# One normalisation of each layer moved to GpSimd, and half 0's tree entry moved ahead of half 1's last expert product

## The diff under test

In the layers, half 1's second subtraction and its two multiplications go from VectorE to GpSimd, with a semaphore of their own (`xn_late`); the multiplications wait until half 0's denominator is done. TensorE turns those rows before half 0's attention output instead of behind it, ScalarE applies scale and offset before the GELU instead of behind it, the queries are projected and mapped ahead of the keys, and the fillers are spread anew. VectorE multiplies half 0's first normalisation behind half 1's queries. Ahead of the trees, half 1's gated sum is cut into parts in later steps, half 0's node scores and decisions stand ahead of half 1's last output product, ScalarE makes the high part of the trees' input, VectorE the low part of half 1's, GpSimd that of half 0's, and the first tree products are ordered by half.

```diff
@@ -355,6 +355,10 @@
...
             return l * 4 + (2 * n + h + 1)
+
+        def rows_count(l, h, n, part):
+
+            return l * 6 + (4 * n + 2 * h + part + 5)
...
@@ -605,7 +609,16 @@
...
                 if l > 0:
+                    pool.wait_ge(S_["var"], norm_count(l - 1, 1, 1) + 2)
+                    own.step(nc.gpsimd.tensor_tensor(yt[:, 1], yt[:, 1], spread(mv[:, 1, :, 0], D), ALU.subtract))
                     root(norm_count(l - 1, 1, 1) + 2, 1)
+                    own.sync()
+                    pool.wait_ge(S_["rstd"], norm_count(l - 1, 1, 1) + 2)
+                    pool.wait_ge(S_["f_den"], l * 2 + 1)
+                    for part in range(2):
+                        tiles = slice(part * (TILES // 2), (part + 1) * (TILES // 2))
+                        nc.gpsimd.tensor_tensor(xn[:, 1, tiles, :], yt[:, 1, tiles, :], spread(rstd[:, 1, tiles], D), ALU.mult
+                                                ).then_inc(S_["xn_late"], 1)
                 for h, n in ((0, 0), (1, 0), (0, 1)):
...
@@ -613,7 +626,7 @@
...
                         pool.wait_ge(S_["ld_g"], 16 * (4 + L2S + TYPES))
-                    pool.wait_ge(S_["xn"], l * 8 + 4 + 6)
+                    pool.wait_ge(S_["xn"], rows_count(l, 0, 1, 1))
                     split(arena[:, f].rearrange("p a n -> p (a n)"), lambda part: w_part(f, part), "g_w")
...
@@ -627,9 +640,8 @@
...
                 split_tree_out(t)
-            for h in HALVES:
-                pool.wait_ge(S_["g_out"], h + 1)
-                split(cf[:, h], lambda part: (xn_r, xf_r)[part][:, h], "h_xl")
+            pool.wait_ge(S_["g_xf"], 3)
+            nc.gpsimd.tensor_tensor(xf_r[:, 0], cf[:, 0], xn_r[:, 0], ALU.subtract).then_inc(S_["h_xl"], 1)
...
@@ -774,12 +786,9 @@
...
-                if h == 0:
-                    keys()
                 act.wait_ge(S_["f_q"], l * 2 + (h + 1))
                 nc.scalar.activation(z(h, 4), ps[h][:, 0, :], ACT.Exp, bias=col(V_BQ, s)).then_inc(S_["f_qe"], 1)
-                if h == 1:
-                    keys()
+                keys()
...
@@ -815,9 +824,9 @@
...
                 ratio(l, 0)
-                gelu_o(l, 0)
                 if not first:
                     affine(l - 1, 1, 1 - s, 1)
+                gelu_o(l, 0)
                 feature_maps(l, 1, s)
...
@@ -849,12 +858,20 @@
...
                     copy(x_part(1, 0), ps[1][:, 2, :], "g_xf")
+                if step == 22:
+                    tree_high(0)
+
+            def tree_high(h):
+
+                act.wait_ge(S_["g_out"], h + 1)
+                copy(xn_r[:, h], cf[:, h], "g_xf")
             experts("g", L2S + TYPES, L2S, enter_goal)
-
-
-            def leaf_number(t):
-                for h in HALVES:
+            tree_high(1)
+
+
+            def leaf_number(t, halves=HALVES):
+                for h in halves:
                     act.wait_ge(S_["h_lb"], 2 * t + h + 1)
...
@@ -871,8 +888,8 @@
...
                                          bias=cols[:, R_LEAF + n:R_LEAF + n + 1]).then_inc(S_["h_relu"], 1)
-                    if n == 0 and h == 1:
-                        leaf_number(0)
+                    if n == 0:
+                        leaf_number(0, (h,))
                     if h == 0:
...
@@ -1117,7 +1134,7 @@
...
-            def experts(k, n_ffns, shares, coef, second, enter):
+            def experts(k, n_ffns, shares, coef, second, enter, by_parts=False):
                 order = Order(LAG[k], n_ffns)
...
@@ -1196,9 +1213,21 @@
...
                         last_share(0)
-                    if step == both + 4:
+                    if step == both + 4 and not by_parts:
                         late_share(1)
+                    if step == both + 5 and by_parts:
+                        gated(1)
+                    if step == both + 6 and by_parts:
+                        share(1, late)
+                    if step == both + 7 and by_parts:
+                        own.link(V.tensor_tensor(z(1, shares), z(1, shares), z(1, shares - 1), ALU.add))
+                        decisions(0)
                 last_share(1)
+
+            def decisions(h):
+                dve.wait_ge(S_["h_sc"], h + 1)
+                V.tensor_scalar(dec[:, h], ps[h][0:TREES * LEAVES, 3, :], node_bias[:, 0:1], 0.0, ALU.add, ALU.is_ge
+                                ).then_inc(S_["h_dec"], 1)
...
@@ -1298,19 +1327,14 @@
...
                     moments(1, own.n)
-                    centred = centred_rows(l - 1, 1, 1)
-                k_done = keys(l, 0)
-                less = queries_less(l, 0)
-                summed = key_sums(0, k_done)
-                queries(0, s, less)
-                denominator(l, 0, summed)
+                queries(0, s, queries_less(l, 0))
+                denominator(l, 0, key_sums(0, keys(l, 0)))
                 weighted_values(l, 0, s)
-                if not first:
-                    scale(l - 1, 1, 1, centred)
                 sums(l, 0, 0)
                 moments(0, own.n)
-                scale(l, 0, 0, centred_after_root(l, 0, 0))
+                centred = centred_after_root(l, 0, 0)
                 queries(1, s, queries_less(l, 1))
+                scale(l, 0, 0, centred)
                 denominator(l, 1, key_sums(1, keys(l, 1)))
...
@@ -1326,7 +1350,7 @@
...
             lead = own.n
-            per += lead + TILES + 1
+            per += lead + TILES
             with dve.Fori(0, LAYERS // 2 - 1) as it:
...
@@ -1359,17 +1383,20 @@
...
             dve.wait_ge(S_["ld_g"], 16 * (4 + L2S + TYPES))
-            experts("g", L2S + TYPES, L2S, type_mask, gate2b, enter_goal)
-
-
-            for h in HALVES:
-                dve.wait_ge(S_["h_sc"], h + 1)
-                V.tensor_scalar(dec[:, h], ps[h][0:TREES * LEAVES, 3, :], node_bias[:, 0:1], 0.0, ALU.add, ALU.is_ge
-                                ).then_inc(S_["h_dec"], 1)
-            for h in HALVES:
+            experts("g", L2S + TYPES, L2S, type_mask, gate2b, enter_goal, by_parts=True)
+
+
+            def selection(h):
                 dve.wait_ge(S_["h_cnt"], h + 1)
...
                                 ALU.is_equal).then_inc(S_["h_stc"], 1)
+
+            selection(0)
+            dve.wait_ge(S_["g_xf"], 4)
+            dve.wait_ge(S_["g_out"], 2)
+            V.tensor_tensor(xf_r[:, 1], cf[:, 1], xn_r[:, 1], ALU.subtract).then_inc(S_["g_xl"], 1)
+            decisions(1)
+            selection(1)
             def final_scores(h):
...
@@ -1765,9 +1792,12 @@
...
-            def turns(l, h, n):
+            def turns(l, h, n, late=False):
                 for part in range(2):
-                    pe.wait_ge(S_["xn"], l * 8 + (4 * n + 2 * h + part + 5))
+                    if late:
+                        pe.wait_ge(S_["xn_late"], l * 2 + (part + 1))
+                    else:
+                        pe.wait_ge(S_["xn"], rows_count(l, h, n, part))
                     for i in range(part * (TILES // 2), (part + 1) * (TILES // 2)):
...
@@ -1809,20 +1839,24 @@
...
                 arrived(s, next_loaded)
-                projections(l, 0, s, first, (1, 0, 2))
+                projections(l, 0, s, first, (0, 1, 2))
                 turns_back(0)
...
                 biases(l, 0, s)
-                keep_warm(7, ps[1][:, 0, :])
+                if first:
+                    keep_warm(7, ps[1][:, 0, :])
+                else:
+                    keep_warm(6, ps[1][:, 0, :])
+                    turns(l - 1, 1, 1, late=True)
+                    keep_warm(2, ps[1][:, 0, :])
                 attn_out(l, 0, s)
-                if not first:
-                    turns(l - 1, 1, 1)
                 projections(l, 1, s, first, (0, 1, 2))
...
                 pe.wait_ge(S_["f_og"], l * 4 + 2)
-                keep_warm(4, ps[0][:, 1, :])
+                keep_warm(6, ps[0][:, 1, :])
                 turns(l, 0, 0)
                 biases(l, 1, s)
+                keep_warm(1, ps[0][:, 0, :])
                 scaled(l, 0, 0)
...
@@ -1875,6 +1909,13 @@
...
                     turn_layers_out(1)
+                if step == 24:
+                    node_scores(0)
+
+            def node_scores(h):
+                pe.wait_ge(S_["g_out"], h + 1)
+                T.matmul(ps[h][0:TREES * LEAVES, 3, :], node_t[:, :], cf[:, h], start=True, stop=True
+                         ).then_inc(S_["h_sc"], 1)
...
@@ -1884,34 +1925,30 @@
...
             pe.wait_ge(S_["ld_h"], 16 * 2 * TREES)
-            keep_warm(4, ps[0][:, 1, :])
-            for h in HALVES:
-                pe.wait_ge(S_["g_out"], h + 1)
-                T.matmul(ps[h][0:TREES * LEAVES, 3, :], node_t[:, :], cf[:, h], start=True, stop=True
-                         ).then_inc(S_["h_sc"], 1)
-            for h in HALVES:
+
+            def node_counts(h):
                 pe.wait_ge(S_["h_dec"], h + 1)
...
-            def leaf_number(t):
+            def leaf_number(t, halves=HALVES):
                 r = slice(t * QUAD, t * QUAD + LEAVES)
-                for h in HALVES:
+                for h in halves:
```

(19 more changed lines are left out.)

## The computation

```python
def attn(x, ...):                      # eight of these layers, x is 1024 rows of 128
    gelu = lambda t: jax.nn.gelu(t, approximate=True)
    fmap = lambda t: jax.nn.elu(t) + 1.0
    for i in range(8):
        residual = x
        Q = fmap(x @ Wq[i] + bq[i]); K = fmap(x @ Wk[i] + bk[i]); value = x @ Wv[i] + bv[i]
        KV = jnp.einsum('nsh,nsh->nh', K, value)
        Ksum = jnp.sum(K, axis=1)
        Z = 1.0 / (Q * Ksum[:, None, :] + 1e-6)
        V = Q * KV[:, None, :] * Z
        x = _ln(gelu(V @ Wo[i] + bo[i]) + residual, ln1_s[i], ln1_b[i])
        residual = x
        h = gelu(x @ W1[i] + b1[i])
        x = _ln(gelu(h @ W2[i] + b2[i]) + residual, ln2_s[i], ln2_b[i])
    return x

def cond2(x, ...):                     # two shared networks and one of three chosen by type
    s0, s1 = dense(x, swi[0], swo[0]), dense(x, swi[1], swo[1])       # relu(x @ wi) @ wo
    eo = dense(x, wi[type_label], wo[type_label])
    g = softmax(relu(concat(eo[:, 0], s0[:, 0], s1[:, 0]) @ g1) @ g2)
    return eo * g[:, 0] + s0 * g[:, 1] + s1 * g[:, 2]

def fff(x, ...):                       # a tree of depth 4; one each for q, k and v
    cur = 0
    for _ in range(4):
        cur = 2 * cur + 1 + (x @ node_w[cur] + node_b[cur] >= 0)
    sel = one_hot(cur - 15, 16)
    hidden = relu(x @ w1 + b1) * sel   # 16 leaves of 64
    return hidden @ w2 + sel @ b2

x = x + attn(...)                      # the eight layers
x = x + softmax(q @ k.T / sqrt(128)) @ v   with q, k, v = fff(cond2(x)) of three trees
```

## Where the time went without the edit

| what | value |
|---|---|
| median of 3 runs | 627.87 us (627.69 to 629.07) |
| the profiled execution's own time | 629.14 us |
| span of the profiled execution | 627.4 us |
| TensorE busy | 572.1 us (91%) |
| VectorE busy | 433.1 us (69%) |
| ScalarE busy | 337.0 us (54%) |
| GpSimd busy | 114.1 us (18%) |
| mean granted TensorE clock | 0.992 of full speed |
| chain that ended last | TensorE 70%, VectorE 20%, ScalarE 4%, issue 3% |

### One profiled run, no edit

How to read it: one execution, slowest core, us unless ns; L and a number is a source line. 1 busy time by engine, 2 the same in 40 slices (tenths; PEclk the granted TensorE clock), 3 DMA queues, 4 the chain that set the end, 5 groups by cost and what they waited for, 6 DMA issues and landing times.

```text
span 627.4 us, 9502 instructions
## 1 busy us (share of the span) xinstructions
PE 572.1 (91%) x3262; PEld 409.7 (65%) x3276; DVE 433.1 (69%) x1049; ACT 337.0 (54%) x554; POOL 114.1 (18%) x98
## 2 busy tenths in 40 slices
PE   8776899999979889989898989999899999899997
PEld 4566677888854556557474646556477887477887
DVE  4799545577497667685848677676856567598954
ACT  4074334344426567575656676565744444298742
POOL 0320240242200111104011130111011663100000
PEclk9899999999999999999999999999999999899999
DMA  4122903540005001010101001010000000000001
GB/s 108 53 60 60 264 4 99 126 98 1 1 0 168 1 2 52 1 51 2 51 0 49 2 6 45 0 51 0 2 1 1 1 0 1 0 2 0 2 1 35
DMA packets 43995, 21.90 MB, mean 35 GB/s; under 512 B 14704, under 2 KB 41067, under 8 KB 43958
## 3 DMA queue, kind: packets, MB, share of 16 engines
q1 hardware_dynamic: 43958, 21.42, 13.1%
HBM read 20.82 MB, written 0.52 MB: 34 GB/s over the span
## 4 chain that ended last, share of the span: by engine, by line
PE 70%; DVE 20%; ACT 4%; issue 3%; DMA 1%; SPq 1%; POOL 0%; DVEq 0%
PE ps L1792 9%; PE ps L1705 9%; PE ps L1687 9%; PE ps L1786 9%; PE ps L1916 5%; PE ps L1942 4%; PE ps L1742 3%; PE ps L1764 3%; PE ps L1949 2%; PE ps L1772 2%; ACT cf L641 2%; PE ps L1431 2%; PE ps L1438 2%; DVE zr L1184 2%; PE ps L1601 1%
## 5 line engine op out<-in xcount | busy, mean ns | idle before, releaser
L736 ACT ACTIVATE zr<-ps 128x512 fp32r<-128x512 f32 x96 | 57.5, 599 | 80.8 <-PE ps L1687 77.2
L1184 DVE SCALAR_TENSOR_TENSOR zr<-ps,zr 128x512 fp32r<-128x512 f32 x96 | 64.6, 689 | 48.7 <-ACT zr L736 48.2
L541 POOL TENSOR_TENSOR rstd<-mv,minus_half 128x4 f32<-128x4 f32 x34 | 38.2, 1123 | 270.3 <-DVE mv L937 270.3
L1792 PEld LDWEIGHTS ps<-wl,z 128*128 128x128 f32 x512 | 64.1, 192 | 17.5 <-issue 9.6
L1792 PE MATMUL ps<-wl,z 128*128 128x128 f32 x512 | 68.4, 276 | 0.0
L1786 PE MATMUL ps<-cf,wl 128*128 128x512 f32 x128 | 63.2, 606 | 3.1 <-ACT cf L641 3.1
L808 ACT ACTIVATE z<-ps,vl 128x512 f32<-128x512 f32 x64 | 43.1, 687 | 25.7 <-PE ps L1786 25.6
L1705 PE MATMUL ps<-zr 128*128 128x512 f32 x144 | 46.7, 405 | 8.0 <-DVE zr L1184 7.8
L1438 PE MATMUL ps<-filler 128*128 128x512 bf16 x195 | 49.3, 390 | 1.8 <-POOL filler L530 0.9
L1742 PE MATMUL ps<-cf,wl 128*128 128x512 f32 x96 | 44.6, 600 | 6.1 <-ACT cf L641 6.1
L1687 PE MATMUL ps<-zr 128*128 128x512 f32 x144 | 45.6, 398 | 1.5 <-DVE zr L1112 1.5
(11 more groups left out here) (267 smaller groups left out, 1177.4 us busy)
## 6 DMA issues: line engine op xcount, KB each, us to landing
wl<-in_L_attn_W SPq DMA_DIRECT2D x16, 256.0 KB
big<-in_L_cond_weight SPq DMA_DIRECT2D x32, 64.0 KB, 1.8
arena<-in_L_cond_expert_wi SPq DMA_DIRECT2D x1, 1024.0 KB, 6.9
arena<-in_L_cond_expert_wo SPq DMA_DIRECT2D x4, 256.0 KB, 7.8
big<-in_L_ffn_q_w SPq DMA_DIRECT2D x2, 512.0 KB, 5.5
big<-in_L_ffn_k_w SPq DMA_DIRECT2D x2, 512.0 KB, 6.8
tree_v<-in_L_ffn_v_w SPq DMA_DIRECT2D x2, 512.0 KB, 7.0
arena<-in_L_cond_share_wi SPq DMA_DIRECT2D x1, 768.0 KB, 6.9
```

Of the source, the lines that this page charges most:

```text
L541: nc.gpsimd.tensor_tensor(rstd[:, half, :], mv[:, half, :, 1], minus_half[:, :], ALU.pow).then_inc(S_["rstd"], 1)
L736: nc.scalar.activation(hidden_part(h, n, 0), ps[h][:, n % 2, :], ACT.Relu).then_inc(S_[k + "_hi"], 1)
L1184: V.scalar_tensor_tensor(hidden_part(h, n, 1), ps[h][:, n % 2, :], 0.0, hidden_part(h, n, 0), ALU.max, ALU.subtract).then_inc(S_[k + "_lo" ...
L1792: ins = T.matmul(ps[h][:, 2, tok(h, i)], z(h, c)[:, tok(h, i)], wl[s][:, 4 * D + FF + c * D:4 * D + FF + (c + 1) * D], start=False, stop=( ...
```

## On the chip

Run time went down by 1.0%.

The changed kernel takes 622.04 us as the median of 4 runs (621.99 to 622.73), against 628.47 us for the kernel before (4 runs, 627.69 to 630.09). The ratio is 0.9899 with a 95% interval from 0.9881 to 0.9916: about 1% faster.

What follows compares the result with a forecast made beforehand. TensorE was taken to set the end, mostly as the engine that others make wait. From 627.9 us, 4.2 us at the tree entry and 2.4 us in the layers came off, giving 621.3 us, range 617.5 to 625.0.

Steps and rivals of the forecast that it cites:

- the two terms of the sum: Gains taken off 627.9 us: 4.2 us going into the trees, and 2.4 us over seven layers.
- the wait for the gated sum: Near the second expert network's end, TensorE stands still behind VectorE's half 1 gated sum; removing this stall gains 3.3 us.
- half 0's earlier start: At the tree entry, half 0's scores and decisions before half 1's last product gain 2.3 of 3.1 us.
- VectorE's work in the way: At the tree entry, moved VectorE work still stands before the last share and takes back 1.4 us.
- hold up the keys by 0.5 us: In the layers, GpSimd's new 128x512 subtraction, estimated at 1.3 us, can delay the keys by 0.5 us.
- undisturbed gain of 0.7 us: In each of seven layers, 0.7 us gained if GpSimd disturbs nobody; half, 0.35 us, taken as likeliest.
- the prediction's two reasons for a small gain: In the layers, half 0's multiplication comes after half 1's queries, and exponentials still wait for a table load; 0.7 us remains.
- The way to the slower side: GpSimd's two multiplications delay attention's output 1 us in each of seven layers, giving 630.7 us; slower by over 0.2%: 0.05.

## Afterwards

### Why the prediction was right in sum and wrong in its parts

**The outcome.** The measured 622.04 us is 0.7 us from the forecast 621.3 us and inside the range from 617.5 to 625.0. That it is so near is in part luck, as the two terms of the sum missed in opposite directions: 4.2 us were forecast for the stretch into the trees (the tree entry) and 5.0 came; 2.4 us were forecast in the layers and 0.8 came. Of the 6.4 us by which the kernel got faster that leaves 0.6 us outside both stretches; in the two profiles the code ahead of the layers, which is the same, differed by 1.40 us, with a granted clock of 0.97 and 0.99.

**The main cause of the gain is the tree entry.** With the tree entry's part alone the kernel took 623.38 us against 627.87; with the layers' part alone it took 628.25 us, no different from before (ratio 0.9992, interval 0.9971 to 1.0014). The stretch from the second network's gate products to the late leaf products fell from 94.74 to 89.75 us, with the whole change and with the tree part alone. Of these 4.99 us, 3.09 are the wait for the gated sum, 0.65 the products right behind it (534.60 - 530.36 = 4.24 us in place of 4.89), and 1.25 what comes after the last output product. The prediction had 3.3 us for the wait, nothing for the products, and 0.9 us for half 0's earlier start (2.3 us, less 1.4 us for VectorE's work in the way).

**The wait for the gated sum was read rightly, its clock was left out.** The prediction counted TensorE's wait of 3.34 us behind VectorE's gated sum. It is gone (0.26 us left). It had a second price that the sum didn't have: in the 11 us around it the granted clock was 0.84, and from the product behind the wait to the end of the last output product it was 4.89 us, against 4.12 to 4.26 us in the kernels whose clock stayed at 1.00: 0.6 to 0.8 us more.

**The two parts of the tree entry overlap.** The gated sum in parts alone shortened the stretch by 3.50 us, half 0's entry ahead of half 1's last product alone by 2.90 us, both together by 4.99 us and not 6.40. Two gains are in both and count once. With each alone the clock was 1.00, which made the products behind the wait 0.77 and 0.63 us shorter. And the entry alone shortened the wait too, by 0.91 us, as it freed VectorE's addition: that took 1.60 us beside GpSimd's split of half 0's sum into a high and a low part, and 0.69 us once GpSimd began later. With the parts in place, half 0's earlier entry adds 91.24 - 89.75 = 1.49 us.

**The layers: the conflict was foreseen, but at the wrong operation and as an average.** The prediction said that GpSimd's new subtraction might hold up the keys by 0.5 us, and took half of an undisturbed gain of 0.7 us, 0.35 us in each layer. The keys were hardly touched: in a short layer they took 0.75 us in place of 0.68. What was held up was VectorE's first query operation, a 128x512 operation with one scalar clamp and one subtraction. In six of seven layers it starts within 0.01 us of GpSimd's subtraction, since the end of VectorE's variance instructions releases both. Where GpSimd got in first the query operation took 1.31 us in place of 0.43, and the layer 34.96 us; where VectorE got in first the layer took 34.13 us. Before, it was 34.69. The same four of seven layers were long with the whole change and with the layers' part alone. Three layers gained 0.48 to 0.54 us and four lost 0.24 to 0.29 us, which makes 242.70 - 242.23 = 0.47 us between the first and the last layer's landmark (0.83 us by the whole stretch), and not 2.4 us. GpSimd's subtraction was priced too high, at 1.3 us; it takes 1.05 us when it isn't held up.

**That this is the cause is shown in both directions.** A memset of 0.10 us ahead of GpSimd's subtraction made VectorE first in all layers: 34.13 to 34.14 us in six of seven, and 619.72 us for the kernel, 2.3 us less than the change. In the seventh, 34.36 us long, VectorE led without it, and the subtraction, now later, held up the keys (1.00 us); there the conflict hit the operation that the prediction had named. A memset ahead of VectorE's query operation made GpSimd first in all: 34.95 to 35.05 us, and 625.33 us. The layers' part of this change is worth 3.5 us when VectorE goes first (242.70 - 239.18 over seven layers) and costs 2.2 us when GpSimd goes first (244.86 - 242.70).

The Trainium skill states the rule in "SBUF — State Buffer", section "Who interferes with whom": VectorE and GpSimd share one pair of ports, `tensor_scalar` among others can take it, and "Issue order, not op shape, decides who blocks." The traces agree where the order can be read. With GpSimd 0.14 us ahead it kept its 1.05 us and VectorE took 1.19; with VectorE 0.12 us ahead it kept its 0.43 us and GpSimd took 1.21. In the ties the recorded starts don't tell who was first; only the durations do.

**The undisturbed gain of 0.7 us a layer was somewhat high.** The short layer compared here took 34.13 us against 34.69, 0.56 us less. Counted from the same place of the layer before, half 0's denominator ended 0.37 us earlier than before (14.05 against 14.42 us), and the remaining 0.19 us came behind it, where half 1's projections no longer wait 0.87 us for their rows. They began 1.47 us earlier, counted from that denominator, but half 1's attention output only 0.22 us. Before, the chain that ended last runs there over these projections; after, over ScalarE's table load (334.75 to 336.03), its scale and offset and its GELU, and then over VectorE with half 0's later multiplication (0.75 us). That multiplication was one of the prediction's two reasons for a small gain; the table load that it named is the exponentials', and the one found on the chain stands ahead of the GELU.

**The way to the slower side did not come.** GpSimd's two multiplications, feared to come 1 us late for the attention's output, ended at 334.76 in a short layer, where the attention's output began at 335.77 with two fillers between; VectorE's weighted values were ready only at 335.72. In a long layer TensorE did wait for them:

```profile
300.11 1.01 PE L1802 MATMUL ps<-kc,xn 128*128 128x128 f32 x4 [0.81 <-POOL xn L620]
```

That cost nothing either: the attention's output began there at 301.64, and its weighted values were ready at 301.58.

### What to carry to other kernels

When two engines that can block each other are released by one semaphore, don't take an average of the two outcomes: look which of them is on the path and give it the start, here with a tiny operation on the other engine. Look again at what the delayed operation meets next, as in the last layer here. A mean duration hides such a tie; the minimum and maximum of a line, and the distances between one fixed instruction of every layer, show it. A wait of TensorE of some microseconds should be costed with the granted clock behind it; that cost is read from start to end of the products behind the wait, since a matmul that fills another wait there is not to be subtracted. Two edits that each remove the same loss must not be added up.

### What the runs showed that was not expected

- A tie within the resolution of the trace (295.11 and 295.12, or 330.07 and 330.08) went the same way for the same layer in two different kernels, for GpSimd in the first, second, third and fifth and for VectorE in the fourth and sixth, and was worth 0.83 us a layer each time. What decides it per layer stays open, and so does why VectorE leads by 0.12 us in the last.
- The keys, VectorE's operation that reads two SBUF tensors, were held up like the one-input query operation. If VectorE's own time (0.68 and 0.43 us) is counted back from its recorded end, it ran from 0.12 to 0.16 us before GpSimd's recorded end in all cases looked at: the keys at 331.21 in the change (0.75 us), the keys at 431.06 with VectorE first (1.00 us), the query operation at 295.12 (1.31 us). How long each stood still depended on how long GpSimd's subtraction still ran.
- The granted clock around one and the same wait was 0.84 in the profile of the kernel before and 0.69 with the layers' part alone, the products behind it took 4.89 and 5.98 us, and the stretch 94.74 and 95.83 us. The wait's price in clock is not the same each time. How much of the spread of the kernel before (627.3 to 632.46 us over 19 runs) comes from that was not tried.
